# Aggregating over whole blocks of edges by a list of visits, with scans for the softmax

**Profile.** One profiled execution on the slowest core, in us unless ns is written; L12 is line 12 of the kernel. 1 busy time (PEld: TensorE's weight loads), 2 busy tenths in 40 slices (PEclk: granted clock), 3 DMA queues, 4 the chain that ended last, 5 costly groups with the idle time before them and its releaser, 6 DMA issues. The chain is left out here.

```text
span 3826.5 us, 45291 instructions
## 1 busy us (share of the span) xinstructions
PE 2673.3 (70%) x10550; PEld 1811.1 (47%) x10551; DVE 1518.6 (40%) x2973; ACT 762.2 (20%) x2605; POOL 1900.6 (50%) x1926
## 2 busy tenths in 40 slices
PE   3249688476766665899989996677777746888900
PEld 2225578243333334666667665333333335666600
DVE  5774555666666653122222223222222232101075
ACT  0136000133333232222222221111111112121200
POOL 0000666366666661666666662566666602666602
PEclk9555555566666665899999998655666666999955
DMA  2012334133333331100000001333333301110001
GB/s 74 27 38 66 144 134 152 40 86 83 85 86 85 83 86 25 26 12 12 12 12 12 14 1 37 85 87 91 89 88 91 88 13 35 19 19 8 8 36 37
DMA packets 124781, 213.24 MB, mean 56 GB/s; under 512 B 56097, under 2 KB 82806, under 8 KB 122422
## 3 DMA queue, kind: packets, MB, share of 16 engines
q0 software_dynamic: 75808, 125.28, 13.2%
q1 hardware_dynamic: 48918, 87.37, 6.8%
HBM read 196.99 MB, written 15.52 MB: 56 GB/s over the span
## 5 line engine op out<-in xcount | busy, mean ns | idle before, releaser
L589 POOL DMA_INDIRECT a0rows<-table,a0idx x462 | 475.3, 1029 | 298.7 <-ACT a0idx L574 176.7
L589 POOL DMA_INDIRECT a1rows<-table,a1idx x444 | 421.8, 950 | 321.5 <-ACT a1idx L574 182.7
L619 PE MATMUL a0ps<-a0rows,a0w 128*128 128x257 f32 x924 | 439.8, 610 | 183.5 <-ACT a0w L786 89.1
L619 PE MATMUL a1ps<-a1rows,a1w 128*128 128x256 f32 x888 | 439.8, 619 | 175.1 <-DMA a1rows<-table,a1idx 119.7
L1050 POOL DMA_INDIRECT erecords<-k_rece x416 | 405.1, 974 | 217.8 <-issue 109.8
L878 PE MATMUL f0up<-k_xnT,f0w 128*128 x1280 | 384.8, 453 | 70.3 <-ACT f0hid L910 37.6
L1050 POOL DMA_INDIRECT records<-k_recg x288 | 300.0, 1042 | 234.7 <-POOLq L956 74.1
L1370 POOL DMA_INDIRECT gt_land<-table_gat,gt_source x281 | 266.3, 948 | 296.9 <-DVEq L1399 142.4
L619 PEld LDWEIGHTS a0ps<-a0rows,a0w 128*128 128x128 f32 x924 | 230.6, 286 | 386.4 <-issue 191.3
L619 PEld LDWEIGHTS a1ps<-a1rows,a1w 128*128 128x128 f32 x888 | 215.5, 285 | 399.4 <-issue 286.1
L888 PE MATMUL f0dn<-f0w,f0hid 128*128 128x256 f32 x1600 | 356.4, 380 | 9.7 <-issue 9.4
(11 more groups left out here) (388 smaller groups left out, 3319.5 us busy)
## 6 DMA issues: line engine op xcount, KB each, us to landing
es_ea<-in_eaT SPq DMA_DIRECT2D x16, 1664.0 KB
es_lane<-lane_row SPq DMA_DIRECT2D x16, 832.0 KB
so_rowl<-glane_row SPq DMA_DIRECT2D x32, 256.0 KB
a0rows<-table,a0idx POOLq DMA_INDIRECT x462
a1rows<-table,a1idx POOLq DMA_INDIRECT x444
erecords<-k_rece POOLq DMA_INDIRECT x416
table<-k_tbl SPq DMA_DIRECT2D x10, 650.0 KB, 3.5
records<-k_recg POOLq DMA_INDIRECT x288
```

The lines of the kernel that those rows point to most:

```text
L589: pool.indirect_dma_start(rows[:, i, 0:TW], None, table, bass.IndirectOffsetOnAxis(ap=idx[:, i:i + 1], axis=0)).then_inc(gathered[i], 16)
L619: nc.tensor.matmul(sum_of(t), w[:, i, :], rows[:, i, 0:width], start=False, stop=False).then_inc(agg_done, 1)
```

**Timings so far.**

| | us |
|---|---|
| time, median of 3 runs | 3832.78 (3825.57 to 3838.27) |
| the profiled execution: its time / its span | 3828.27 / 3826.5 |
| busy PE / DVE / ACT / POOL | 2673.3 / 1518.6 / 762.2 / 1900.6 |
| POOL gathers of the first / second aggregation, busy | 475.3 (x462) / 421.8 (x444) |
| mean of one such gather instruction, first / second | 1.029 / 0.950 |
| PE matmuls of the first / second aggregation, busy | 439.8 / 439.8 |

**Task.**

```python
# first aggregation: attention, softmax over the edges that share a dst
h = x @ Wn.T + bn
e = edge_attr @ We.T + be
a = leaky_relu(sum((h[src] + e) * attn), 0.01)
m = segment_max(a, dst)
a = exp(a - m[dst])
a = a / (segment_sum(a, dst)[dst] + 1e-16)
out = relu(segment_sum(h[src] * a, dst))
...
# second aggregation: a sparse matrix, rows = src, cols = dst
h = x @ W
agg = segment_sum(edge_weight * h[dst], src)
h = relu(batchnorm(agg + bias))
```

**Patch.** Both aggregations now go through the edges in 70 whole blocks of six chunks, in their order, whatever tile they belong to. A list holds the visits: pairs of a tile and a block that has edges of it, 70 + 25 - 1 = 94 of them. A block is gathered once, into one of two sets of six row buffers, and multiplied in every visit; the result of a visit (six matmuls into one of two banks) is added by VectorE to an accumulator in SBUF. The weights of a visit are two VectorE instructions over 128x768, a comparison and a product. The sync engine passes on the landings of the gathers through one semaphore. A set of row buffers is free when the last visit of its block is through, a count that is read from a second list.

The first aggregation's softmax takes the largest score of each edge's node by scans over all edges, laid out as 104 rows of 512, in both directions, carries between the rows, and takes one exponential over all edges; the division and the relu follow at the end for all tiles together. The records that the second aggregation reads are sorted without gaps between tiles. The setup loses a reduction over all partitions on GpSimd with the tables behind it; the ranking of edges loses a few small instructions for each tile; GpSimd gets four instructions beside the sort of the third graph's edges. The diff, cut to its core (the carries between the scans' rows are left out):

```diff
-KB = -(-NC // BG) + 1
+NB = -(-NC // BG)
+VISITS = NB + NT - 1
+RQ = 4
+RR, RW = NC // RQ, RQ * P
...
-            nc.gpsimd.partition_all_reduce(spanmax[:].rearrange("p a c -> p (a c)"),
-                                           span[:].rearrange("p a c -> p (a c)"), P, bass.bass_isa.ReduceOp.max).then_inc(wide, 1)
...
+            visit_tables(nc, v, S, last, S)
...
             def rank_tile(t):
-                nc.vector.tensor_scalar(base[:], blocks[:], float(GB), None, ALU.mult)
...
-                nc.vector.tensor_scalar(under[:], starts[:], incl[:, NC - 1:NC], None, ALU.is_lt)
+                nc.vector.tensor_tensor(base[:, bass.ds(t + 1, 1)], base[:, bass.ds(t, 1)], incl[:, NC - 1:NC], ALU.add)
...
-                nc.vector.tensor_reduce(cnt[:], under[:], AX.X, ALU.add)
...
-                nc.vector.tensor_scalar(cnt[:], cnt[:], 1.0, None, ALU.max)
...
-                nc.vector.tensor_tensor(blocks[:], blocks[:], cnt[:], ALU.add)
-                v.drain()
-                nc.vector.tensor_copy(row[:, bass.ds(t + 1, 1)], blocks[:])
...
+def visit_tables(nc, v, S, last, to):
+    nc.vector.tensor_tensor(last[:], last[:], S.lane[0:NB, 0:1], ALU.add)
+    v.drain()
+    nc.vector.tensor_scalar(to.passed[:], S.iota[0:NB, 0:P], last[:, 0:1], None, ALU.is_gt)
+    nc.vector.tensor_scalar(to.free[:], last[:], float(BG), float(BG + 2 * BG), ALU.mult, ALU.add)
+    v.drain()
+
+
+def count_visits(nc, pe, S, ps, at, to):
+    nc.tensor.matmul(ps[0:1, at:at + P], S.ones[0:NB - 1, 0:1], to.passed[0:NB - 1, :], start=True, stop=True)
+    return nc.tensor.matmul(ps[0:1, at + P:at + P + NB], to.free[:, 0:1], S.ident[0:NB, 0:NB], start=True, stop=True)
+
+
+def keep_visits(nc, v, S, ps, at, visit, release):
+    nc.vector.tensor_tensor(visit[0:1, 0, :], S.iota[0:1, 0:VISITS], ps[0:1, at:at + VISITS], ALU.subtract)
+    nc.vector.tensor_copy(visit[0:1, 1, :], ps[0:1, at:at + VISITS])
+    nc.vector.tensor_copy(release[0:1, :], ps[0:1, at + P:at + P + NB])
 
...
+            with pool.Fori(0, NB // 2) as o:
+                for u in range(2):
                     pool.reg_add(count, count, 1)
                     pool.wait_ge(indexed, 1)
                     pool.wait_ge(indexed, count)
+                    for i in range(BG):
+                        at = (u * BG + i) * TW
+                        pool.indirect_dma_start(rows[:, at:at + TW], None, table,
+                                                bass.IndirectOffsetOnAxis(ap=idx[:, u, i:i + 1], axis=0)).then_inc(gathered[u][i], 16)
+
+        @block.sync
+        def _(sp):
+            with sp.Fori(0, NB // 2) as o:
+                for u in range(2):
+                    for i in range(BG):
+                        sp.wait_ge(gathered[u][i], o * 16 + 16)
+                        sp.sem_inc(landed, 1)
 
...
+            with pe.Fori(0, VISITS // 2) as o:
+                for u in range(2):
+                    v = pe.snap(2 * o + u)
+                    g = pe.value_load(visit[0:1, 1, bass.ds(v, 1)], min_val=0, max_val=NB - 1)
+                    at = pe.snap(nc.s_assert_within(g % 2 * (BG * TW), 0, BG * TW, skip_runtime_bounds_check_because="a remainder by 2"))
+                    pe.wait_ge(evac, v + 1)
+                    pe.wait_ge(weighed, v + 1)
                     for i in range(BG):
+                        pe.wait_ge(landed, g * BG + i + 1)
+                        nc.tensor.matmul(ps[u][:, 0:width], w[:, u, i, :], rows[:, bass.ds(at + i * TW, width)],
+                                         start=(i == 0), stop=(i == BG - 1)).then_inc(agg_done, 1)
 
...
+            def share_out(n, u):
+                t = tile_at(v, n)
+                c = v.snap(nc.s_assert_within((n - t) * BG, 0, (NB - 1) * BG, skip_runtime_bounds_check_because=
+                                              "a visit's number less its tile's is its block's"))
+                wide = lambda a: a[:, bass.ds(c, BG)].unsqueeze(2).to_broadcast([P, BG, P])
+                nc.vector.tensor_tensor(same[:, u, :, :], S.iota[:, bass.ds(t * P, P)].unsqueeze(1).to_broadcast([P, BG, P]), wide(node),
+                                        ALU.is_equal)
                 v.drain()
+                nc.vector.tensor_tensor(w[:, u, :, :], same[:, u, :, :], wide(share), ALU.mult).then_inc(weighed, 1)
+
+            def add_up(n, u):
+                t = tile_at(v, n)
+                part = acc[:, bass.ds(t * width, width)]
+                v.wait_ge(agg_done, n * BG + 3 * BG)
+                nc.vector.tensor_tensor(part, part, ps[u][:, 0:width], ALU.add).then_inc(evac, 1)
+
+            if softmax:
+                nc.vector.memset(carry[:], -BIG)
+                for d in range(2):
+                    nc.vector.tensor_tensor_scan(mass[:, d, :], S.away[:, d, :], S.away[:, d, :], 0.0, ALU.min, ALU.min)
+                v.drain().then_inc(tailed, 1)
+                v.wait_ge(rowed, 2)
+                nc.vector.tensor_tensor_scan(best[:, 1, :], S.away[:, 1, :], psB[0:RR, :], -BIG, ALU.add, ALU.max)
+                v.drain().then_inc(scanned, 1)
+                nc.vector.tensor_tensor_scan(best[:, 0, :], S.away[:, 0, :], psF[0:RR, :], -BIG, ALU.add, ALU.max)
+                v.drain().then_inc(scanned, 1)
+                nc.vector.memset(share[:, NC:NB * BG], 0.0)
+                v.wait_ge(turned, 2)
+                nc.vector.tensor_copy(reach_row[0:1, :, :], psS[0:1, 0:2 * P].rearrange("p (d r) -> p d r", d=2)[:, :, 0:RR])
...
+                nc.vector.tensor_tensor(top[:], S.score[:, 0:NC], top[:], ALU.subtract)
+                v.drain().then_inc(centred, 1)
+                v.wait_ge(expd, 1)
+            share_out(v.snap(0), 0)
+            share_out(v.snap(1), 1)
+            v.wait_ge(cleared, 1)
+            with v.Fori(1, VISITS // 2) as o:
+                for u in range(2):
+                    n = v.snap(2 * o + u)
+                    add_up(v.snap(n - 2), u)
+                    share_out(n, u)
+            for u in range(2):
+                add_up(v.snap(VISITS - 2 + u), u)
                 v.drain()
+            if not softmax:
+                return
...
+            nc.vector.tensor_tensor(acc3[:, 0:HELD, 0:D], acc3[:, 0:HELD, 0:D],
+                                    rden[:, 0:HELD].unsqueeze(2).to_broadcast([P, HELD, D]), ALU.mult)
             v.drain()
+            nc.vector.scalar_tensor_tensor(x3[:, 0:HELD, :], acc3[:, 0:HELD, 0:D], 0.0, x3[:, 0:HELD, :], ALU.max, ALU.add)
+            v.wait_ge(scaled, 1)
+            nc.vector.tensor_tensor(x3[:, HELD:NT, :], x3[:, HELD:NT, :], acc3[:, HELD:NT, 0:D], ALU.add)
...
+            for u in range(2):
+                nc.scalar.copy(idx[:, u, :], source[:, u * BG:(u + 1) * BG]).then_inc(indexed, 1)
+            acc3 = acc[:].rearrange("p (t d) -> p t d", d=width)
+            if softmax:
+                nc.scalar.preload_act_table(ACT.Exp)
+                nc.scalar.copy(acc3, S.zeros[:, 0:1].unsqueeze(2).to_broadcast([P, NT, width])).then_inc(cleared, 1)
+                act.wait_ge(centred, 2)
+                nc.scalar.activation(share[:, 0:NC], top[:], ACT.Exp).then_inc(expd, 1)
+            else:
+                nc.scalar.copy(acc3, S.bias_row[:].unsqueeze(1).to_broadcast([P, NT, D])).then_inc(cleared, 1)
+            with act.Fori(1, NB // 2) as o:
+                for u in range(2):
+                    g = act.snap(2 * o + u)
+                    ready = act.value_load(release[0:1, bass.ds(g - 2, 1)], min_val=3 * BG, max_val=(VISITS + 2) * BG)
+                    act.wait_ge(agg_done, ready)
+                    nc.scalar.copy(idx[:, u, :], source[:, bass.ds(g * BG, BG)]).then_inc(indexed, 1)
+            if softmax:
+                act.wait_ge(ratio, 1)
+                for t in range(HELD, NT):
+                    ins = nc.scalar.activation(acc3[:, t, 0:D], acc3[:, t, 0:D], ACT.Relu, scale=rden[:, t:t + 1])
+                ins.then_inc(scaled, 1)
```

More of the change, by code:

```diff
@@ L155, in emit_setup @@
     sem = S.sem
-    made, loaded, tables, wide, prods, dve1, cols, small = (sem("su_" + n) for n in (
-        "made", "loaded", "tables", "wide", "prods", "dve1", "cols", "small"))
+    made, loaded, prods, dve1 = (sem("su_" + n) for n in ("made", "loaded", "prods", "dve1"))
     laned = sem("su_laned")
@@ L168, in emit_setup @@
         tilei = sb("tilei", [P, NCP], I32)
[L169 to L176, removed]
+        first_dst, last = sb("firstdst", [NB, 1], I32), sb("last", [NB, 1], F32)
         spj = sb("spj", [P, NC], I32)
@@ L244, in _ @@
             nc.vector.tensor_copy(S.bias_attn[:], ps[:, 3:4])
[L246 to L250, removed]
-            v.drain()
[L252 to L277, removed]
+            keep_visits(nc, v, S, ps, 8, S.visit0, S.release0)
             v.drain()
@@ L289, in _ @@
             for k in range(KD):
[L290 to L296, removed]
+                nc.tensor.matmul(ps[:, 3:4], attn_wide[:, k, :], bsum[:, k:k + 1], start=(k == 0), stop=(k == KD - 1))
```

(89 more changed lines are left out.)

301 lines of the change are left out of this document (94 added, 207 removed).

**Forecast.** It took gathers and TensorE to be nearly equal loads, most blocks running at the gathers' pace. Savings of 87 us (first aggregation), 30 (second) and 20 (setup and ranking) sum to 137, giving about 3695 us, range 3620 to 3780.

**Effect.** Run time went down by 1.1%.

The changed kernel takes 3792.85 us (median), the kernel before 3833.95 in the same comparison: a ratio of 0.9885, with a 95% interval of 0.9867 to 0.9904, so 41 us less, where 139 less had been forecast. One other execution took 5649.28 us, and is left out of the ratio. The profiled execution took 3803.93 us, its span is 3802.2, 24 us less than the span before.

The account below looks back on a forecast made before the run.

Parts of the forecast that it names:

- most blocks run at the gathers' pace of 1.25 us: Both aggregation loops: 420 gathers issue in 525 us; with part of the further visits' cost, each loop takes 625 us.
- the round trip of six buffers: Aggregation loops before the change: with six row buffers, gather-to-matmul time limits the loop along with issue, 1.63 and 1.5 us a chunk.
- The 5.2 us that were to be the round trip: Loops before the change: a matmul that waited for its rows began 5.2 us after what was taken as its gather's start.
- The extra visits, 24 x 5 us a loop, in part made up: Each loop: 24 further visits each hold a set of row buffers some 5 us more, 120 us, partly made up.
- The rival to the forecast: Sets freed whole put gathers and TensorE in sequence: loops 730 us, kernel near 3860; slower by over 0.3% given 0.07.
- The second loop, forecast 30 us shorter: Second aggregation: its loop goes from 660 to 630 us.
- TensorE needs 94 x 6.5 = 611 us: TensorE, each loop: 94 visits of six matmuls, 5.5 us plus about 1 us between visits, nearly the gathers' load.
- The first aggregation from 752 to 665 us: First aggregation: 625 us loop plus 20 us beyond loop and start; about 665 us including the start, 87 us less.
- the wide passes at the end: End of the first aggregation: wide passes after the loop add some 15 us.
- 20 us from setup and ranking: Setup and ranking: losing small VectorE work saves an estimated 20 us together.

**Why the prediction was wrong.**

The main cause of the small gain is that the gathers do not run at their own pace, with or without further visits: with the 24 further visits left out of each loop, a loop still took 624 us, 97 more than the 527 that GpSimd needs to issue 420 gathers. Of these 97, 83 and 73 us in the two loops are pauses of GpSimd, and in 34 of the 38 pauses the trace shows TensorE's completions arriving in a burst, after a time in which they were held back; why they are is open. The forecast took 3695 us (3620 to 3780) for a kernel that took 3792.85: the direction was right, the gain less than a third of what was said.

- **The step that failed: most blocks run at the gathers' pace of 1.25 us, so a loop takes 625 us, 525 of issue and what is left of 24 x 5 for the extra visits.** The issue pace itself was right. But the 97 us over it were there before a single further visit was paid, and used up the whole allowance; the loops with all 94 visits took 688. The kernel before had the same surplus: its second loop took 663 us for 444 x 1.256 = 558 us of issue, 105 over. The forecast put that down to the round trip of six buffers, and let it go with twelve. It does not go: with one visit a block the loops took 624 us with 12 row buffers, and 631 and 627 with 30. The 5.2 us that were to be the round trip pair the wrong two rows. By the semaphores that the trace gives for each gather and each wait, the matmul of 2704.54 waited for the gather of 2700.57, and the gather of 2699.32 was used by the matmul of this weight load, 2.9 us after its start:

```profile
2702.24 0.50 PEld L619 LDWEIGHTS a1ps<-a1rows,a1w 128*128 128x128 f32 x2 [0.76 <-issue]
```

With 1.2 us for the matmul that is over 3 us less than the 7.5 us in which six gathers are issued, so in such a stretch six buffers do not hold GpSimd up.

- **The extra visits, 24 x 5 us a loop, in part made up.** The size was near, but it came on top of the 97 us. Without the 48 further visits of both loops the kernel was 95 us faster, 2 us a visit (111 us in a series where the relay through the sync engine was left out too); the pauses of GpSimd next to them, 24 of 5.8 us, look like 139 us in the second loop, but part of those move elsewhere when the visits go.
- **Whole sets freed at once.** The rival to the forecast named it and its direction was right: freeing row buffers chunk by chunk made the kernel 39 us faster, a third set of six buffers 76 us. The second loop, forecast 30 us shorter, came out 25 us longer in the traces (663 to 688): 30 us of issue saved by 24 gathers fewer, 20 lost as a gather takes 0.998 us and not 0.950, the rest in longer pauses. In another series of measurements, in a kernel with the first aggregation changed and the second as before, the two forms were level: the old second loop took 661 us, the changed first loop 663, at a granted clock of 0.70 and not 0.66. So the 25 us are those of one series.
- **TensorE needs 94 x 6.5 = 611 us, nearly the same load.** Not the limit as a load. Its busy time in a loop is 492 to 497 us for 564 matmuls, and with five sets of buffers and one visit a block it was busy 47% of the time while the loop still took 631 us. What does cost is when it is late: in one pause of the changed kernel whose records were read one by one, a second visit took 8.9 us, where six matmuls in a row took 5.5 us before the change.
- **The slower gathers were not in the sum**, though the first loop before the change showed 1.029 us a gather against 0.950 in the second. Gathers that ran beside VectorE's 128x768 passes took 1.61 and 1.67 us. In the old second loop, whose VectorE instructions read one tensor and two scalars, none took over 1.03. The Trainium skill ("SBUF — State Buffer", section "SBUF: two separate sides") says that a VectorE instruction with two SBUF inputs and a GpSimd instruction that reads SBUF exclude each other. The traces agree: both passes have two SBUF inputs.
- **The first aggregation from 752 to 665 us.** It came from 759.6 to 705.3 us, up to the next stage. The scans beat the forecast: the first matmul comes 17.9 us after the first gather and not 31.6. From the last matmul's start to the next stage it takes 17.2 us, 9 more than before the change (8.3), in which the wide passes at the end lie, forecast at 15. The gain is 42 gathers at 1.25 us, 53 us, and 14 of the scans, less what the pauses and the ending take.
- **20 us from setup and ranking.** The layernorm stage starts 9.2 us earlier (41.9 and not 51.1 us), but the first gather only 3.2 us. Part of it goes in the graph's edge sort: the first four of its 32 VectorE comparisons of 128x1024 took 2.0 to 2.9 us each beside GpSimd's added instructions (118.0 to 133.9 us of the span), and the other 28 took 1.21 us, as all of them did before the change (1.22).

**What to carry to other kernels.**

Add up what a loop's limiting engine does at its own pace and set it beside the loop before the change: what is over it needs a named cause before a change may be credited with removing it, and here more row buffers removed none of the 100 us. A wait that the profile names (139 us of pauses, 130 us of TensorE's issue) is not a price: remove its owner in an experiment, and see whether the loop gets shorter or only the name changes. When blocks are no longer aligned to tiles, the blocks that straddle are few, but they hold everything that is freed per block; of what was tried, a third set gained 76 us, freeing by chunk 39, and five sets no more than three.

**What the runs showed of the hardware.**

- **Late completions.** While GpSimd issues gathers back to back, TensorE's completions now and then reach ScalarE and VectorE late, about 8 us in the two cases that were followed, and those of two blocks together. The record of the semaphore that the matmuls step shows it directly: in one case nothing for 5.6 us, then nine steps 43 ns apart. A burst like it, of three steps or more, lies in 131 of the 142 pauses of the four kernels with one visit a block, and in 28 of the 48 of the changed kernel. In those two cases the index copy started 4.2 and 4.4 us after the start of the last gather before the pause. With one visit a block, two sets of buffers, fixed row addresses and no relay through the sync engine it comes once in exactly 24 gathers. More row buffers hardly changed the number of pauses (21 and 17 in the two loops with 12 buffers, 18 and 16 with 30) and did not make the loop shorter. Each of the kernels with one visit a block loses 95 to 110 us a loop over the gathers' pace, of which the pauses are 70 to 84. Why the completions come late is open: the relay and TensorE's register work were taken away without effect, as was the shortage of row buffers; more sets of weights and banks, a pause of GpSimd's own between blocks, and gathers of more rows each, were not tried.
- **Slow register instructions.** The trace's records of the engines' own register, branch and semaphore instructions, which the page of the profile leaves out, show 0.04 us in the median. But 405 of the changed kernel's took 0.65 to 0.75 us, 213 on TensorE, 127 on the sync engine and 65 on VectorE; before the change none did on TensorE (78 on VectorE and 88 on ScalarE). They come in stretches of some 6 to 7 us in the changed kernel, and such a stretch ends in, or less than 2 us before, 44 of the 48 pauses of its two loops. With fixed row addresses and no relay TensorE has none, but VectorE has 116, and the loop is as long. So they and the late completions look like two signs of one thing; which of them causes the other, or what causes both, is not shown.
- **One series is not another.** The same changed first loop took 688, 686 and 663 us in three series, and the kernel before 3783 to 3839 us, more than the whole gain of the change. It is not the chip alone: the 3783 and the 3839 us, and the 663 and the 686, were measured under the same chip number. With the 663 went a higher granted clock (0.70, against 0.66 in the loop of 688).
